# Strassen's seven half-size products for x times the weights in a graph network layer on one NeuronCore

## The chip, the cores and the metric

The kernel runs on one core of a Trainium2 chip. The metric is the device time of one launch in microseconds, the median of the runs shown. The engines are named as the profile names them: PE (TensorE), with its weight loads as PEld, DVE (VectorE), ACT (ScalarE), POOL (GpSimd) and SP (SyncE, which here only issues transfers).

## What is computed

Sixteen graphs of 512 nodes with 256 features each go through one layer of a graph network, all in float32:

```python
Xw = X @ Wv + bv
sj = Xw @ aw[:d, 0]
si = Xw @ aw[d:, 0]
e = leaky_relu(sj[:, None, :] + si[:, :, None] + ab[0], 0.2)
alpha_matrix = A * exp(e)
transition = alpha_matrix / (sum(alpha_matrix, -1) + 1e-12)
H, Xk = 0, X
for k in range(3):
    H = H + Xk @ Wk[k] + bk[k]
    Xk = einsum('bij,bjd->bid', transition, Xk)
out = layernorm(X + relu(H))
```

The kernel uses that the transition can be applied after the weights: H = x W0 + T (x W1 + T (x W2)) plus biases, with T the transition. So each graph needs x times three 256x256 matrices (and two score columns that carry Wv and aw), and T applied twice.

## The kernel before

A graph has four blocks of 128 nodes (NB = 4), and the 256 features are two tiles of 128 (KB = 2). To keep float32 accuracy each matmul operand is split into a high part, rounded to fp32r, and the low rest (`xT_hi`, `xT_lo`, `w_hi`, `w_lo`, `al_hi`, `al_lo`, `g2_hi`, `g2_lo`, `v_hi`, `v_lo`), and each product is three matmuls: hi*hi, hi*lo, lo*hi.

Per graph PE runs four stages. `products_a` (lines 371 to 373): x times W1 and W2 together, 512 columns, 4 blocks x 2 tiles x 3 = 24 matmuls into `ps_a`. `products_b` (lines 394 to 396): x times W0 and the two score columns, 258 columns, 24 matmuls into `ps_b`. `apply_1` (lines 421 to 425): alpha times x W2, 48 matmuls of 256 or 258 columns; the two columns of ones beside `g2_hi` give the row sums. `apply_2` (lines 436 to 438): alpha times v, 48 matmuls of 256 columns.

The order of each engine's work is written out by hand, and the engines meet by counting semaphores. PE's loop (line 502 of the source, two graphs in a turn) interleaves three graphs: the graph at g4 is in `apply_2`, the one at g4 + 4 in `apply_1`, the one at g4 + 8 in the products (a graph counts 4). One such round of PE is called a step below.

ACT copies `products_a` out of PSUM (`leave_a`, lines 553 and 554: `g2_hi` and `g1`), rounds x (`split_x`, 545), takes the exponentials (572), rounds alpha (`alpha_high`, 580) and v (`v_high`, 587), and does the layer norm (`deviation` 594, `normalise` 604) and the stores. DVE takes the low parts (`g2_low` 741, `split_x` 719, `alpha_low` 757, `v_low` 784), adds the bias to `products_b` (`leave_b`, 728), multiplies by the adjacency (`times_adj`, 751), divides by the row sums (`row_sums`, `invert`, `combine`, 765 to 778) and makes h and y (`hidden` 790, `residual` 802). POOL has the small layer-norm steps on two columns (`mean` 311, `norm` 319 to 328) and x's low part of two graphs at the start (303). SP issues the loads in a fixed order: x transposed (`load_xT`), the adjacency, the score row's turn through DRAM (`spread_si`), x. Inputs have two buffers each.

Of the kernel before, what the change touches and what calls it, by code (L numbers as in the profile page):

```python
# [33 lines left out]
P = 128  # L34
# [7 lines left out]
def build(nc, xT, adjT, x, WvT, a_bv, Wk, bk, si_row, out):  # L42
# [4 lines left out]
    assert NB == 4 and KB == 2 and STEPS == 3 and G % 2 == 0  # L47
    WA = 2 * D
    WB = D + 2
    SJ, SI = D, D + 1  # L50
    U1 = D + 2
    PAIR = NB // 2
    HALF = N // 2

# [10 lines left out]

    with ExitStack() as ctx:
# [16 lines left out]
        bias_parts = sb("bias_parts", [P, D + 2])  # L83
        warm_tile = sb("warm_tile", [P, D], F32R)
        ones = sb("ones", [P, P])
        bias_row = sb("bias_row", [P, WB])
        ident = sb("ident", [P, P])

        xT_in = [sb(f"xT_in{u}", [P, KB, N]) for u in range(PAR)]
        adj_in = [sb(f"adj_in{u}", [P, NB, N]) for u in range(PAR)]  # L90
        x_in = [sb(f"x_in{u}", [P, NB, D]) for u in range(PAR)]
        xT_hi = [sb(f"xT_hi{u}", [P, KB, N], F32R) for u in range(PAR)]
        xT_lo = [sb(f"xT_lo{u}", [P, KB, N], F32R) for u in range(PAR)]
        g0s = [sb(f"g0s{u}", [P, NB, WB]) for u in range(PAR)]
        g1 = [sb(f"g1_{u}", [P, NB, D]) for u in range(PAR)]
# [5 lines left out]
        alpha = sb("alpha", [P, NB, N])  # L101
        al_hi = [sb(f"al_hi{u}", [P, NB, N], F32R) for u in range(PAR)]
        al_lo = [sb(f"al_lo{u}", [P, NB, N], F32R) for u in range(PAR)]
        denom = sb("denom", [P, NB])
        rcp = [sb(f"rcp{u}", [P, NB]) for u in range(PAR)]
        v = [sb(f"v{u}", [P, NB, D]) for u in range(PAR)]
        v_hi = [sb(f"v_hi{u}", [P, NB, D], F32R) for u in range(PAR)]
        v_lo = [sb(f"v_lo{u}", [P, NB, D], F32R) for u in range(PAR)]
        h = sb("h", [P, NB, D])
        y = [sb(f"y{u}", [P, NB, D]) for u in range(PAR)]  # L110
# [14 lines left out]
        res = [sb(f"res{u}", [P, NB, D]) for u in range(PAR)]  # L125

        ps_a = ps("ps_a", [P, 2, WA])
        ps_b = ps("ps_b", [P, 2, 512])
        ps_u = ps("ps_u", [P, NB, 512])

# [10 lines left out]
        x_loaded = [sem(f"x_loaded{u}") for u in range(PAR)]  # L141
        stored = [sem(f"stored{u}") for u in range(PAR)]
# [12 lines left out]
        w12_ready = sem("w12_ready")  # L155

        xh_ready = sem("xh_ready")
        x_split = sem("x_split")
        wa_done = sem("wa_done")
        wb_done = sem("wb_done")  # L160
        g1_ready = sem("g1_ready")
# [33 lines left out]
        last_stored = sem("last_stored")  # L195

# [4 lines left out]
        LOOPED = 4 * (G - 2)  # L201

        @block.sync
        def _(sp):
            def load_xT(q, u, first=False):
                if not first:
                    sp.wait_ge(x_split, done(8 * q + 4 * u, -4))
                sp.dma_start(xT_in[u][:, :, :], xT_of[q, u]).then_inc(xT_loaded[u], 16)

            def load_adj(q, u, first=False):  # L210
                if not first:
                    sp.wait_ge(alpha_done, done(8 * q + 4 * u, -4))
                sp.dma_start(adj_in[u][:, :, :], adjT_of[q, u]).then_inc(adj_loaded[u], 16)

            def load_x(q, u, first=False):
                if not first:
                    sp.wait_ge(y_done, done(8 * q + 4 * u, -4))
                sp.dma_start(x_in[u][:, :, :].rearrange("p b d -> p (b d)"), x_of[q, u]).then_inc(x_loaded[u], 16)

            def load_w(k, cols, loaded):  # L220
                sp.dma_start(w_raw[:, :, cols], Wk[k].rearrange("(k p) n -> p k n", p=P)).then_inc(loaded, 16)

            load_w(1, slice(0, D), w1_loaded)
            load_w(2, slice(D, WA), w2_loaded)
# [784 lines left out]
```

## Time and profile before

| | |
|---|---|
| median of 3 runs | 337.18 us (336.97 to 337.56) |
| profiled execution | 337.06 us |
| its span, first to last instruction | 335.2 us |
| granted TensorE clock over the span | 0.997 |
| busy: PE / DVE / ACT / POOL | 98% / 78% / 64% / 21% |

A matmul's busy time in the profile is longer than its share of PE's time, since matmuls are pipelined and the records overlap. What a matmul costs PE is the distance between starts.

### The profile page before, as it was taken

To read this page: it belongs to the slowest core of one execution; us is meant where nothing else is said; L and a number is where in the kernel's file an instruction comes from. 1 tells how busy PE (TensorE), PEld (TensorE's weight loads), DVE (VectorE), ACT (ScalarE), POOL (GpSimd) and SP (SyncE) were. 2 spreads that over 40 slices of the span, in tenths; PEclk is the share of its full clock that TensorE was granted. 3 is DMA by queue.
4 is the path that set the end of the run, shared out by engine and by line. 5 is a ranking of instruction groups with operands and counts; after the bars stand their busy time and mean duration, and the time that the engine had idled before them with its cause. 6 is when DMAs were issued, how large, how long until landed. Compare 5 with 4: busy or idle time off the path is not lost.

```text
span 335.2 us, 7181 instructions
## 1 busy us (share of the span) xinstructions
PE 327.0 (98%) x2348; PEld 309.0 (92%) x2348; DVE 262.2 (78%) x623; ACT 213.4 (64%) x479; POOL 71.2 (21%) x139
## 2 busy tenths in 40 slices
PE   8999999999999999999999999999999999999991
PEld 7899999999899999989999899999989999898991
DVE  3687978779687886978789686887968789695975
ACT  3666268577574948657586665947657485765853
POOL 1202011303122050222304122040222204021133
PEclk9999999999999999999999999999999999999998
DMA  7736343424535143453424537243553424203013
GB/s 259 307 125 222 125 150 120 135 99 189 156 126 203 53 175 133 177 167 125 131 96 180 156 125 211 81 149 123 188 156 125 180 55 186 81 27 131 1 66 125
DMA packets 13487, 47.11 MB, mean 141 GB/s; under 512 B 1823, under 2 KB 3362, under 8 KB 11426
## 3 DMA queue, kind: packets, MB, share of 16 engines
q1 hardware_dynamic: 10754, 38.84, 33.8%
q10 hardware_dynamic: 2720, 8.13, 6.2%
q8 instruction: 5, 0.08, 0.1%
q14 instruction: 8, 0.07, 0.1%
HBM read 38.54 MB, written 8.42 MB: 140 GB/s over the span
## 4 chain that ended last, share of the span: by engine, by line
PE 93%; DMA 2%; POOL 1%; ACT 1%; issue 1%; DVE 0%; ACTq 0%; POOLq 0%; DVEq 0%
PE ps_u L421 9%; PE ps_a L372 9%; PE ps_a L373 9%; PE ps_a L371 9%; PE ps_u L425 9%; PE ps_u L423 8%; PE ps_u L437 8%; PE ps_u L436 8%; PE ps_u L438 8%; PE ps_b L396 4%; PE ps_b L394 4%; PE ps_b L395 4%; DMA wvT<-WvT_dram 2%; ACT res L594 1%; PE ps_u L394 1%
## 5 line engine op out<-in xcount | busy, mean ns | idle before, releaser
L438 PE MATMUL ps_u<-v_hi,al_lo 128*128 128x256 f32 x256 | 72.1, 282 | 0.0
L436 PE MATMUL ps_u<-v_hi,al_hi 128*128 128x256 f32 x256 | 72.0, 281 | 0.0
L437 PE MATMUL ps_u<-v_lo,al_hi 128*128 128x256 f32 x256 | 72.0, 281 | 0.0
L421 PE MATMUL ps_u<-g_hi,al_hi 128*128 128x258 f32 x240 | 68.2, 284 | 0.0
L425 PE MATMUL ps_u<-g_hi,al_lo 128*128 128x258 f32 x240 | 67.7, 282 | 0.0
L423 PE MATMUL ps_u<-g_lo,al_hi 128*128 128x256 f32 x240 | 67.5, 281 | 0.0
L553 ACT ACTIVATE g_hi<-ps_a 128x256 fp32r<-128x256 f32 x64 | 24.6, 385 | 50.4 <-PE ps_a L373 50.4
L751 DVE SCALAR_TENSOR_TENSOR alpha<-alpha,factors,adj_in 128x512 f32<-128x512 f32 x64 | 45.3, 749 | 12.7 <-ACT alpha L572 12.4
L372 PE MATMUL ps_a<-w_lo,xT_hi 128*128 128x512 f32 x124 | 49.2, 397 | 0.0
L371 PE MATMUL ps_a<-w_hi,xT_hi 128*128 128x512 f32 x124 | 49.0, 395 | 0.0
L373 PE MATMUL ps_a<-w_hi,xT_lo 128*128 128x512 f32 x124 | 49.0, 395 | 0.0
L437 PEld LDWEIGHTS ps_u<-v_lo,al_hi 128*128 128x128 f32 x256 | 48.3, 189 | 0.6
L436 PEld LDWEIGHTS ps_u<-v_hi,al_hi 128*128 128x128 f32 x256 | 48.3, 189 | 0.6
L438 PEld LDWEIGHTS ps_u<-v_hi,al_lo 128*128 128x128 f32 x256 | 48.0, 187 | 0.0
L741 DVE TENSOR_TENSOR g_lo<-ps_a,g_hi 128x256 fp32r<-128x256 f32 x64 | 27.0, 421 | 25.3 <-ACT g L554 25.3
L423 PEld LDWEIGHTS ps_u<-g_lo,al_hi 128*128 128x128 f32 x240 | 45.6, 190 | 0.6
L421 PEld LDWEIGHTS ps_u<-g_hi,al_hi 128*128 128x128 f32 x240 | 45.2, 188 | 0.9 <-issue 0.2
L425 PEld LDWEIGHTS ps_u<-g_hi,al_lo 128*128 128x128 f32 x240 | 45.4, 189 | 0.0
L604 ACT ACTIVATE res<-y,shift,rstd 128x256 f32<-128x256 f32 x60 | 32.6, 592 | 19.8 <-POOL shift L328 19.8
L572 ACT ACTIVATE alpha<-si_wide,g0s 128x512 f32<-128x512 f32 x60 | 41.8, 726 | 0.6 <-DMA si_wide<-si_row 0.6
L319 POOL TENSOR_SCALAR var_eps<-dev_sum 128x2 f32<-128x2 f32 x30 | 6.0, 201 | 166.2 <-ACT res L594 165.2
L580 ACT ACTIVATE al_hi<-alpha 128x1024 fp32r<-128x1024 f32 x32 | 34.0, 1063 | 8.9 <-DVE alpha L751 8.6
(110 smaller groups left out, 686.8 us busy)
## 6 DMA issues: line engine op xcount, KB each, us to landing
adj_in<-adjT_dram SPq DMA_DIRECT2D x16, 1024.0 KB, 4.8
x_in<-x_dram SPq DMA_DIRECT2D x16, 512.0 KB, 5.3
xT_in<-xT_dram SPq DMA_DIRECT2D x15, 512.0 KB, 6.0
out_dram<-res ACTq DMA_DIRECT2D x14, 512.0 KB, 2.7
si_wide<-si_row SPq DMA_DIRECT2D x15, 256.0 KB, 4.6
w_raw<-Wk_dram SPq DMA_DIRECT2D x3, 256.0 KB, 4.3
out_dram<-res SPq DMA_DIRECT2D x1, 512.0 KB, 2.6
xT_in<-xT_dram ACTq DMA_DIRECT2D x1, 256.0 KB, 4.1
```

The source lines that it names most:

```text
L371: nc.tensor.matmul(bank, xT_hi[u][:, k, rows], w_hi[:, k, 0:WA], start=k == 0, stop=False)
L372: nc.tensor.matmul(bank, xT_hi[u][:, k, rows], w_lo[:, k, 0:WA], start=False, stop=False)
L373: end = nc.tensor.matmul(bank, xT_lo[u][:, k, rows], w_hi[:, k, 0:WA], start=False, stop=k == KB - 1)
L421: nc.tensor.matmul(bank[:, 0:U1], al_hi[u][:, j, cols], g2_hi[u][:, j, :], start=j == 0, stop=False)
L423: nc.tensor.matmul(bank[:, 0:D], al_hi[u][:, j, cols], g2_lo[u][:, j, :], start=False, stop=False)
L425: end = nc.tensor.matmul(bank[:, 0:U1], al_lo[u][:, j, cols], g2_hi[u][:, j, :], start=False, stop=j == NB - 1)
L436: nc.tensor.matmul(bank, al_hi[u][:, j, cols], v_hi[u][:, j, :], start=j == 0, stop=False)
L437: nc.tensor.matmul(bank, al_hi[u][:, j, cols], v_lo[u][:, j, :], start=False, stop=False)
L438: end = nc.tensor.matmul(bank, al_lo[u][:, j, cols], v_hi[u][:, j, :], start=False, stop=j == NB - 1)
L572: nc.scalar.activation(alpha[:, b, :], ps_b[:, 0, :] if early else si_wide[:, :], ACT.Exp, scale=-0.8, bias=g0s[u][:, b, SJ:SJ + 1])\
L580: nc.scalar.activation(al_hi[u][:, rows, :], alpha[:, rows, :], ACT.Copy).then_inc(alh_ready, 2)
L751: nc.vector.scalar_tensor_tensor(alpha[:, b, :], alpha[:, b, :], factors[u][:, b, 0:1], adj_in[u][:, b, :], ALU.max, ALU.mult).then_inc(al ...
```

## The change

For graphs 2 to 14 the two stages `products_a` and `products_b` become one Strassen product (the form of Winograd with fifteen sums). x is cut into quarters by node half and feature tile, and the weights, now laid out as [2 feature tiles, 2 column halves, 386 columns], are cut by feature tile and column half: half 0 holds W1 and the first half of W0 with a score column, half 1 holds W2 and the second half of W0 with the other score column (386 = 256 + 130). Seven products M1 to M7, each of two blocks of 128 nodes by 386 columns, replace eight. Each is three matmuls (hi*hi, hi*lo, lo*hi), 42 for a graph. Graphs 0, 1 and 15 keep the old products.

The four sums of weight quarters (`t_raw`, `t_hi`, `t_lo`) are made once at the start on POOL. The four sums of x's quarters (`s_raw`) are made for each graph on POOL, rounded on ACT (`split_sums`) and have their low part taken on POOL. M1, M6, M7 and M4 go one after another into the same bank of `ps_a`, and ACT reads the bank between them (`snap_1`, `snap_2`, `snap_3`, `leave_c21`); M2, and M5 and M3, go into `ps_b`, and DVE adds what ACT read (`c11`, `c22`, `c12`). The bias is then added on POOL (`add_bias`), `g2_hi` is rounded on ACT and `g2_lo` taken on POOL; x's low part moves from DVE to POOL (`low_quarters`). Since the new tiles need room, `xT`, x, v, y and the result have one buffer where they had two.

The core of the diff:

```diff
+            def sum_x(g4, u):
...
+                one, two = slice(0, HALF), slice(HALF, N)
+                pool.wait_ge(xT_loaded[u], loads(g4, u))
...
+                nc.gpsimd.tensor_tensor(s_raw[:, 0, :], xT_raw[:, 0, two], xT_raw[:, 1, two], ALU.add)\
+                    .then_inc(s_summed, 1)
+                nc.gpsimd.tensor_tensor(s_raw[:, 2, :], xT_raw[:, 0, one], xT_raw[:, 0, two], ALU.subtract)\
+                    .then_inc(s_summed, 1)
+                pool.wait_ge(s_summed, fast(g4, 2))
+                nc.gpsimd.tensor_tensor(s_raw[:, 1, :], s_raw[:, 0, :], xT_raw[:, 0, one], ALU.subtract)\
+                    .then_inc(s_summed, 1)
+                pool.wait_ge(s_summed, fast(g4, 3))
+                nc.gpsimd.tensor_tensor(s_raw[:, 3, :], xT_raw[:, 1, one], s_raw[:, 1, :], ALU.subtract)\
+                    .then_inc(s_summed, 1)
...
+            def low_quarters(g4, u):
...
+                pool.wait_ge(xh_ready, done(g4, 4))
+                pool.wait_ge(s_summed, fast(g4, 4))
+                nc.gpsimd.tensor_tensor(xT_lo[u][:, :, 0:HALF], xT_raw[:, :, 0:HALF],
+                                        xT_hi[u][:, :, 0:HALF].bitcast(F32), ALU.subtract).then_inc(x_split, 2)
+                nc.gpsimd.tensor_tensor(xT_lo[u][:, 1, HALF:N], xT_raw[:, 1, HALF:N],
+                                        xT_hi[u][:, 1, HALF:N].bitcast(F32), ALU.subtract).then_inc(x_split, 2)
...
+            def low_sums(g4, u):
+                pool.wait_ge(sh_ready, fast(g4, 4))
+                nc.gpsimd.tensor_tensor(s_lo[u][:, :, :], s_raw[:, :, :], s_hi[u][:, :, :].bitcast(F32), ALU.subtract)\
+                    .then_inc(s_ready, 4)
...
+            def add_bias(g4, u, half, part):
...
+                source = c_two if part else c_one[u]
+                nc.gpsimd.tensor_tensor(g0s[u][:, rows, part, :], source[:, rows, D:CW],
+                                        bias_row[:, part:part + 1, :].to_broadcast([P, 2, PW]), ALU.add)\
+                    .then_inc(g0s_ready, 1)
...
+            def low_g2(g4, u, half):
...
+                rows = slice(2 * half, 2 * half + 2)
+                pool.wait_ge(g2h_ready, fast(g4, 4 - 2 * half))
+                nc.gpsimd.tensor_tensor(g2_lo[u][:, rows, :], c_two[:, rows, 0:D], g2_hi[u][:, rows, 0:D].bitcast(F32),
+                                        ALU.subtract).then_inc(g2_ready, 2)
```

POOL's step and its start (`sum_weights` is four sums of 386 columns, `low_weights` one instruction of 4 x 386):

```diff
+            sum_weights()
+            low_x(4, 1)
+            sum_x(8, 0)
+            low_quarters(8, 0)
+            low_weights()
+            low_sums(8, 0)
...
+            def step(g4, u, first=False, block_next=False, sums_ahead=True):
...
+                if first:
+                    sum_x(g4 + 12, 1 - u)
+                if block_next:
+                    low_x(g4 + 12, 1 - u)
+                else:
+                    low_quarters(g4 + 12, 1 - u)
+                    low_sums(g4 + 12, 1 - u)
+                if not first:
+                    norm(g4 - 4, 0)
+                if sums_ahead:
+                    sum_x(g4 + 16, u)
+                if not first:
+                    norm(g4 - 4, 1)
+                add_bias(g4 + 8, u, 0, 0)
+                low_g2(g4 + 8, u, 1)
+                add_bias(g4 + 8, u, 1, 0)
+                add_bias(g4 + 8, u, 1, 1)
+                add_bias(g4 + 8, u, 0, 1)
                 mean(g4, 0)
                 mean(g4, 1)
+                low_g2(g4 + 8, u, 0)
```

PE's products and its step:

```diff
+            def m1(g4, u, r):
...
+                three(ps_a[:, r, 0:CW], quarter(xT_hi[u], 0, 0, r), quarter(xT_lo[u], 0, 0, r), w_hi[:, 0, 0, :],
+                      w_lo[:, 0, 0, :], start=True).then_inc(m1_done, 2)
...
+            def m6(g4, u, r):
...
+                if r == 0:
+                    pe.wait_ge(s_ready, fast(g4, 4))
...
+                pe.wait_ge(snap1_ready, fast(g4, 2 * r + 2))
+                three(ps_a[:, r, 0:CW], combo(s_hi[u], 1, r), combo(s_lo[u], 1, r), t_hi[:, 1, :], t_lo[:, 1, :])\
+                    .then_inc(m6_done, 2)
...
+            def step(g4, u, fast_next=True):
...
+                both(m2, g4 + 8, u)
+                both(m6, g4 + 8, u)
+                both(m5, g4 + 8, u)
+                both(m7, g4 + 8, u)
+                apply_2(g4, u, 0)
+                both(m4, g4 + 8, u)
+                apply_2(g4, u, 1)
+                both(m3, g4 + 8, u)
+                apply_2(g4, u, 2)
+                apply_2(g4, u, 3)
+                apply_1(g4 + 4, 1 - u, 0)
+                apply_1(g4 + 4, 1 - u, 1)
+                apply_1(g4 + 4, 1 - u, 2)
+                if fast_next:
+                    both(m1, g4 + 12, 1 - u)
+                apply_1(g4 + 4, 1 - u, 3)
```

m5 waits for `c11`, m7 for `snap_2`, m4 for `snap_3`, m3 for `c22`. ACT's and DVE's parts:

```diff
+            def snap_1(g4, r):
+                act.wait_ge(m1_done, fast(g4, 2 * r + 2))
...
+                nc.scalar.activation(snap[r][:, :], ps_a[:, r, 0:CW], ACT.Copy).then_inc(snap1_ready, 2)
...
+                if fast_ahead:
+                    split_quarters(g4 + 16, u)
+                    split_sums(g4 + 16, u)
...
+                if snap_next:
+                    snap_1(g4 + 12, 0)
+                    snap_1(g4 + 12, 1)
+                factor(g4 + 8, u)
+                deviations(g4, 0)
...
+            def c11(g4, u, r):
+                dve.wait_ge(m2_done, fast(g4, 2 * r + 2))
+                dve.wait_ge(snap1_ready, fast(g4, 2 * r + 2))
+                nc.vector.tensor_tensor(c_one[u][:, r, :], ps_b[:, r, 0:CW], snap[r][:, :], ALU.add).then_inc(c11_done, 2)
...
+                row_sums(g4, u, 1)
+                invert(g4, u, 1)
+                combine(g4, u, 1)
+                c11(g4 + 8, u, 0)
+                c11(g4 + 8, u, 1)
                 v_low(g4, u, 0)
                 v_low(g4, u, 1)
+                times_adj(g4 + 4, 1 - u, 0)
+                c22(g4 + 8, u, 0)
+                c22(g4 + 8, u, 1)
+                hidden(g4, u, 0)
                 times_adj(g4 + 4, 1 - u, 1)
                 alpha_low(g4 + 4, 1 - u, 0)
+                c12(g4 + 8, u, 0)
+                c12(g4 + 8, u, 1)
+                turn_si(g4 + 8, u)
                 alpha_low(g4 + 4, 1 - u, 1)
+                for b in range(1, NB):
+                    hidden(g4, u, b)
+                for b in range(NB):
+                    residual(g4, b)
                 row_sums(g4 + 4, 1 - u, 0)
                 invert(g4 + 4, 1 - u, 0)
                 combine(g4 + 4, 1 - u, 0)
```

SP loads x transposed into the one buffer after POOL's `low_quarters` of the graph before (`x_split`), and x after the last `residual` of the graph before (`y_done`):

```diff
+                if xT_next:
+                    load_xT(q4, g4 + 16, u)
+                load_adj(q3, g4 + 12, 1 - u)
+                spread_si(g4 + 8)
+                load_x(q1, g4 + 4, 1 - u)
```

## Rows read from the trace of the kernel before

**Rows 1.** The page: span, busy time by engine, shares of the last chain.
```profile
span 335.2 us, 7181 instructions
PE 327.0 (98%) x2348; PEld 309.0 (92%) x2348; DVE 262.2 (78%) x623; ACT 213.4 (64%) x479; POOL 71.2 (21%) x139
PE 93%; DMA 2%; POOL 1%; ACT 1%; issue 1%; DVE 0%; ACTq 0%; POOLq 0%; DVEq 0%
```

**Rows 2.** Busy time by stretch, one graph's worth of the loop.
```profile
core 0: us, PE busy (x) PEld busy (x) DVE busy (x) ACT busy (x) POOL busy (x), PEclk, DMA share, GB/s
170.00:190.00 20.00, 20.00 (x146) 18.93 (x145) 16.19 (x39) 13.26 (x31) 4.39 (x8) 1.00 0.43 144
```

**Rows 3.** Timeline of PE (start us, us): starts that bound runs of equal matmuls.
```profile
170.41 0.39 PE L371 MATMUL ps_a<-w_hi,xT_hi 128*128 128x512 f32 x1
...
171.81 0.28 PE L436 MATMUL ps_u<-v_hi,al_hi 128*128 128x256 f32 x1
...
173.96 0.29 PE L436 MATMUL ps_u<-v_hi,al_hi 128*128 128x256 f32 x1
...
176.84 0.28 PE L394 MATMUL ps_b<-w_hi,xT_hi 128*128 128x258 f32 x1
```

**Rows 4.** Instructions by line, DVE and ACT: busy us, mean ns.
```profile
L728 DVE TENSOR_TENSOR g0s<-ps_b,bias_row 128x258 f32<-128x258 f32 x56 | 23.9, 427 | 5.9
...
L553 ACT ACTIVATE g_hi<-ps_a 128x256 fp32r<-128x256 f32 x64 | 24.6, 385 | 50.4 <-PE ps_a L373 50.4
L587 ACT ACTIVATE v_hi<-v 128x512 fp32r<-128x512 f32 x32 | 20.3, 634 | 4.9 <-DVE v L778 4.9
L580 ACT ACTIVATE al_hi<-alpha 128x1024 fp32r<-128x1024 f32 x32 | 34.0, 1063 | 8.9 <-DVE alpha L751 8.6 <-issue 0.2
```

**Rows 5.** Instructions by line, POOL's one wide form and its pow.
```profile
L324 POOL TENSOR_TENSOR rstd<-var_eps,minus_half 128x2 f32<-128x2 f32 x30 | 21.1, 703 | 4.8 <-POOL var_eps L319 2.4
L303 POOL TENSOR_TENSOR xT_lo<-xT_in,xT_hi 128x1024 fp32r<-128x1024 f32 x2 | 4.8, 2394 | 20.5 <-ACT xT_hi L545 20.5
```

**Rows 6.** One line's instructions each, POOL: ns min/median/max.
```profile
L311 POOL TENSOR_SCALAR minus_mean<-y_sum x30: 214/265/1222, 42.7 to 323.8; 128x2 f32<-128x2 f32 x30
...
L328 POOL TENSOR_TENSOR shift<-minus_mean,rstd x30: 196/320/1008, 45.9 to 327.3; 128x2 f32<-128x2 f32 x30
```

**Rows 7.** Timelines of DVE and POOL, two short POOL instructions beside wide DVE ones.
```profile
177.96 1.22 DVE L757 TENSOR_TENSOR al_lo<-alpha,al_hi 128x1024 fp32r<-128x1024 f32 x1
...
178.22 1.00 POOL L328 TENSOR_TENSOR shift<-minus_mean,rstd 128x2 f32<-128x2 f32 x1 [0.17 <-POOL rstd L324]
...
182.79 1.23 DVE L719 TENSOR_TENSOR xT_lo<-xT_in,xT_hi 128x1024 fp32r<-128x1024 f32 x1
...
182.94 1.14 POOL L311 TENSOR_SCALAR minus_mean<-y_sum 128x2 f32<-128x2 f32 x1 [0.43 <-DVE y L802]
```

**Rows 8.** Timelines of POOL and DVE, the first wide POOL instruction and DVE beside it.
```profile
12.67 2.38 POOL L303 TENSOR_TENSOR xT_lo<-xT_in,xT_hi 128x1024 fp32r<-128x1024 f32 x1 [10.82 <-ACT xT_hi L545]
...
13.83 0.43 DVE L728 TENSOR_TENSOR g0s<-ps_u,bias_row 128x258 f32<-128x258 f32 x1 [0.29 <-PE ps_u L396]
```

**Rows 9.** Instructions by line, DVE's forms with two operands from SBUF.
```profile
L751 DVE SCALAR_TENSOR_TENSOR alpha<-alpha,factors,adj_in 128x512 f32<-128x512 f32 x64 | 45.3, 749 | 12.7 <-ACT alpha L572 12.4
...
L757 DVE TENSOR_TENSOR al_lo<-alpha,al_hi 128x1024 fp32r<-128x1024 f32 x32 | 38.9, 1216 | 0.0
...
L802 DVE SCALAR_TENSOR_TENSOR y<-h,x_in 128x256 f32<-128x256 f32 x62 | 23.3, 411 | 0.1
...
L784 DVE TENSOR_TENSOR v_lo<-v,v_hi 128x512 fp32r<-128x512 f32 x32 | 20.6, 683 | 0.5 <-ACT v_hi L587 0.5
```

**Rows 10.** DMA issues: us from issue to landing.
```profile
xT_in<-xT_dram SPq DMA_DIRECT2D x15, 512.0 KB, 6.0
```

**Rows 11.** Timelines of DVE and PE at the start: graph 1's first product, and w's low part.
```profile
9.90 0.70 DVE L807 TENSOR_TENSOR w_lo<-w_raw,w_hi 128x516 fp32r<-128x516 f32 x1 [0.19 <-ACT w_hi L622]
...
16.90 0.28 PE L394 MATMUL ps_u<-w_hi,xT_hi 128*128 128x258 f32 x1
```

More of the change, by code:

```diff
@@ L378, in products_b @@
             def products_b(g4, u, b, start=False):
[L380 to L382 removed]
+                if g4 == 0 and b % 2 == 0:
                     pe.wait_ge(x_split, done(g4, b + 2))
@@ L746, in times_adj @@
+            def times_adj(g4, u, half):
                 dve.wait_ge(exp_done, done(g4, 2 * half + 2))
@@ L860, in _, with step @@
             combine(0, 0, 0)
-            def step(g4, u, prepare=True, split=True, x_loads=0, adj_loads=0):
-                g2_low(g4 + 4, 1 - u, 0)
+            g2_low(4, 1, 0)
+            row_sums(0, 0, 1)
+            invert(0, 0, 1)
+            combine(0, 0, 1)
+            g2_low(4, 1, 1)
+            v_low(0, 0, 0)
+            v_low(0, 0, 1)
+            g2_low(4, 1, 2)
+            times_adj(4, 1, 0)
+            g2_low(4, 1, 3)
+            times_adj(4, 1, 1)
+            dve.wait_ge(t_summed, 4)
+            hidden(0, 0, 0)
+            alpha_low(4, 1, 0)
+            c11(8, 0, 0)
+            c11(8, 0, 1)
+            hidden(0, 0, 1)
+            alpha_low(4, 1, 1)
+            c22(8, 0, 0)
+            c22(8, 0, 1)
+            hidden(0, 0, 2)
+            residual(0, 0)
+            hidden(0, 0, 3)
+            residual(0, 1)
+            c12(8, 0, 0)
+            c12(8, 0, 1)
+            turn_si(8, 0)
+            residual(0, 2)
+            residual(0, 3)
+            row_sums(4, 1, 0)
+            invert(4, 1, 0)
+            combine(4, 1, 0)
+            def step(g4, u):
                 row_sums(g4, u, 1)
@@ L937, in _ @@
-            v_low(LOOPED + 4, 1, 1)
+            for g in range(1, LOOP_FROM):
+                step(4 * g, g % 2)
+            with dve.Fori(4 * LOOP_FROM, 4 * LOOP_TO, PAIR4) as pair4:
+                step(pair4, 1)
+                step(pair4 + 4, 0)
+            for g in range(LOOP_TO, G - 3):
+                step(4 * g, g % 2)
+            TWO, ONE = LAST4 - 8, LAST4 - 4
+            row_sums(TWO, 1, 1)
+            invert(TWO, 1, 1)
+            combine(TWO, 1, 1)
+            leave_b(LAST4, 1, 0)
@@ new lines, in _ @@
+            leave_b(LAST4, 1, 1)
+            v_low(TWO, 1, 0)
+            v_low(TWO, 1, 1)
+            leave_b(LAST4, 1, 2)
+            times_adj(ONE, 0, 0)
+            leave_b(LAST4, 1, 3)
+            turn_si(LAST4, 1, blockwise=True)
+            g2_low(LAST4, 1, 0)
+            times_adj(ONE, 0, 1)
+            alpha_low(ONE, 0, 0)
+            hidden(TWO, 1, 0)
+            hidden(TWO, 1, 1)
+            alpha_low(ONE, 0, 1)
+            for b in range(2, NB):
+                hidden(TWO, 1, b)
@@ new lines, in _ @@
+            for b in range(NB):
+                residual(TWO, b)
+            times_adj(LAST4, 1, 0)
+            row_sums(ONE, 0, 0)
+            invert(ONE, 0, 0)
+            combine(ONE, 0, 0)
+            g2_low(LAST4, 1, 1)
+            row_sums(ONE, 0, 1)
+            invert(ONE, 0, 1)
+            combine(ONE, 0, 1)
+            v_low(ONE, 0, 0)
+            v_low(ONE, 0, 1)
+            g2_low(LAST4, 1, 2)
+            times_adj(LAST4, 1, 1)
+            g2_low(LAST4, 1, 3)
+            alpha_low(LAST4, 1, 0)
```

913 lines of the change are left out of this document (562 added, 351 removed).

## The prediction

> **What bounds the kernel now.** I read the page first: PE is busy for 98% of the span and makes 93% of the chain that ended last [rows 1]. Then the stretches: in the loop each 20.00 us hold 20.00 us of PE, while DVE has 16.2, ACT 13.3 and POOL 4.4 us of work [rows 2]. So PE is never idle there and a graph costs exactly its matmuls. Then PE's timeline, for what a matmul costs, which is the distance between starts and not the 0.28 or 0.39 us of the records. Six matmuls of 512 columns stand between 170.41 and 171.81 us, 0.2333 us each; 24 of 256 or 258 columns between 173.96 and 176.84 us, 0.1200 us each [rows 3]. A graph has 24 of the first and 24 + 48 + 48 of the second: 5.60 + 2.88 + 11.52 = 20.00 us, the period just read. The profiled execution took 337.06 us, 1.86 more than its span [rows 1] and 0.12 under the median 337.18; the sum below is made against 337.06.
>
> **What PE gains.** The change takes 24 x 0.2333 + 24 x 0.1200 = 8.48 us from a graph and gives it 42 matmuls of 386 columns. That width isn't in the trace. Its neighbours bound it at 0.1200 and 0.2333 us (5.0 to 9.8 us for 42, so from 3.4 us gained to 1.3 us lost). On the line between them, 130/256 of the way, it is 0.1776 us, and 42 cost 7.46; I take that, since columns are what separates the two neighbours. PE then needs 18.98 us a graph, 1.02 less. Thirteen graphs: 13.3 us. If nothing else came to bound a step, the time would be 323.8 us.
>
> **What DVE and ACT pay.** DVE loses four `g2_low`, about as long as `leave_b`, four `leave_b` at 0.427 and x's low part (some 1.2 us, as its like below), 4.6 us, and gains six additions of 386 columns out of PSUM. Scaled from 258 columns (0.427 us, [rows 4]) at most by the columns they take 0.64 each, 3.8 in all. So its 16.2 us [rows 2] become about 15.4. ACT loses eight copies at 0.385 and one rounding at 1.063 (4.1 us) and gains eight copies of 386 columns, between 0.385 and 0.634 each, near 0.5 (4.0), two roundings of 512 columns at 0.634 (1.3), and x's quarters and sums (about 1.0 + 1.06) [rows 4]: 13.3 becomes 16.5 of 18.98 us. Both fit. ACT works in order, though, and `snap_1`, for which PE's m6 waits, stands behind `split_sums`, which waits for POOL's `sum_x`: a late POOL reaches PE through ACT's queue.
>
> **What POOL pays.** POOL gets, for each graph, three instructions for x's quarters' and sums' low parts (512, 256 and 1024 elements a partition), four sums of 256, four `add_bias` of 260 and two `low_g2` of 512: 13 instructions, 4880 elements. The only wide one in the trace took 2.394 us for 1024 elements [rows 5]; one on two columns takes 0.20 us [rows 6]. Between these an element costs (2.394 - 0.20) / 1022 = 2.147 ns, so 0.75 us for 256, 1.30 for 512. The 13 take 13 x 0.20 + 4880 x 2.147 ns = 13.1 us. (With no fixed part, 2.338 ns an element, 11.4 us, the low bound.) Layer norm's own eight small instructions are two each of mean, variance, pow and shift, 2 x (0.2 + 0.2 + 0.70 + 0.2) = 2.6 us [rows 5, 6]. Waits of 0.17 us between dependent ones and 0.43 between the two means [rows 7] add 1.4. Together 17.1 us a graph, where 18.98 are to be had.
>
> **Whether it can have them.** This is the step that decides. Short POOL instructions, 0.20 us at best, sometimes take over 1 us [rows 6]. The timeline shows when: one issued at 178.22 ended at 179.22, just as DVE's `al_lo` of 177.96 to 179.18 ended; one issued at 182.94 ended at 184.08, as DVE's `xT_lo` of 182.79 to 184.02 ended [rows 7]. Both DVE instructions read two operands from SBUF. Where DVE reads one from PSUM (`g0s` at 13.83 us), it runs beside a wide POOL subtraction and takes the usual 0.43 us, POOL 2.38 [rows 8]. So a DVE instruction with two SBUF operands holds POOL off until it ends. The Trainium skill, page "SBUF — State Buffer", section "Who interferes with whom", says so too, and adds the other direction: a DVE instruction with two SBUF inputs and a GpSimd instruction that reads SBUF exclude each other, and whichever starts second fully blocks until the first has finished. The first half agrees with the 1.00 and 1.14 us just read; for the second no wide pair overlaps here, and by it DVE would lose as well, on the way to PE. The rule speaks against this change, and the sum below needs only the half that the rows show.
>
> In a step DVE has, of this kind, four `times_adj` at 0.749, two `alpha_low` at 1.216, two `v_low` at 0.683 and four `residual` at 0.411 [rows 9]: 8.4 us. `c11`, `c22`, `c12`, `combine` and `hidden` read PSUM and are free. Bounds on what the 8.4 cost POOL: nothing, if all fell beside POOL's waits and fixed parts; all of it, if none did. POOL streams for 10.5 of its 17.1 us, 61%. I see no reason for DVE to hit or to miss the streaming, so I take 61% of 8.4, 5.1 us: **POOL's cycle is 22.2 us, between 17.1 and 25.5**, against 20.00 now. Nor is POOL ever far ahead: `mean` waits for `residual` at the end of DVE's step, and only then come the next step's `low_quarters` and sums. `sum_x` waits for x's load besides, which now has one buffer, is issued when `low_quarters` ends and lands 6.0 us later [rows 10], while `low_sums` and the first `norm` fill only 2.4 + 1.4 us. That is up to 2.2 us more in POOL's cycle; I take none, since DVE's instructions use up that wait, and leave it to the range. SP's other queue-mates, the adjacency and the score row, keep their conditions and I cost them at nothing; the 20 us between two loads of a kind is their cover.
>
> **The ends.** At the start `sum_weights` (four sums of 386, 0.20 + 0.83 us each, 4.5 with the waits) comes ahead of graph 1's x low part (2.4 us). From w's rounding, after which DVE starts at 9.90, that gives 16.8 us, and PE wants it at 16.90 [rows 11]; DVE's two subtractions there push it over, and graph 0's alpha then meets POOL's sums. Between 0 and 4 us, I take 2. In the last stage no wide POOL work is left: nothing.
>
> **Sum.** POOL has its full load in 11 steps; in the last two the sums ahead are gone and PE sets 18.98. 337.06 + 11 x 2.2 - 2 x 1.02 + 2 = **361.2 us**. With a cycle of 21 us it is 348, with 23.5 about 375; the likeliest case by itself spans 346 to 385.
>
> **Rivals.**
> (a) POOL keeps up and PE stays the bound; it ends faster. The place is POOL's cycle, the price what DVE's 8.4 us cost it, and the point from which this case wins is a cycle of 20.0, a price under 2.9 us, a third of the 8.4. Against it: all 30 shifts have a median of 0.32 us where 0.20 would do [rows 6], in a kernel where POOL is mostly idle. For it: both sides are hand-ordered and may fall beside each other, and 39% of POOL's time is not streaming. At 18.98 us a step it gives 323.8, with 0 to 2 us at the start; with POOL unblocked but held for the load, 17.1 + 2.2 = 19.3 us, 337.06 - 11 x 0.7 - 2 + 1 = 328. Range 323 to 332. Chance 28%.
> (b) The price is near the break-even, 337 us within its 0.2%. Chance 6%.
> (c) No overlap at all: 25.5 us a cycle, 337.06 + 11 x 5.5 = 397, and DVE, blocked in its turn, brings `c11` and `c22` late, for which m5 and m3 wait. Chance 7%.
> (d) The change doesn't do what it says: 386 columns cost PE as much as 512. Then PE needs 21.3 us and 13 graphs give 337.06 + 17 = 354. Chance 2%.
>
> **How the numbers follow.** The forecast, 361 us, has 57%. Slower by over 0.2%, which is about what a measurement of this kernel can tell from no change, is the forecast, (c) and (d), 66%; faster is (a), 28%; the same is (b), 6%. The range must reach to (a), since leaving it out would leave 28%: 324 to 385 leaves out about the upper part of (c) and the tails, under 2 in 10.
>
> **What would show it.** Right: PE's busy share falls to about 85 to 90%, with waits before m6, m1 and `apply_1` for POOL (`s_lo`, `xT_lo`, `g2_lo`) or for ACT's `snap_1` behind `split_sums`. POOL is busy for most of each step, its 1024-element subtractions stretch beyond 2.4 us where DVE's `al_lo` or `alpha` run, or DVE's stretch beyond 1.22 and 0.75; a step takes about 22 us; the 386-column matmuls start 0.178 us apart. Wrong: POOL's and DVE's wide instructions overlap with their times of now, steps last 19 us and PE has no gaps; or the gaps of PE end with DMA, or with ACT while POOL is idle, which would name another cause.

## The result, and the profile after

The changed kernel takes 353.13 us (median; 352.26 to 353.92) against 337.08 before: a ratio of 1.0474, 95% interval 1.044 to 1.0509. Of the profiled execution the page's first lines and its chain that ended last:

```profile
span 350.7 us, 7386 instructions
PE 322.7 (92%) x2270; PEld 310.3 (88%) x2270; DVE 309.3 (88%) x584; ACT 253.8 (72%) x532; POOL 257.0 (73%) x314
PE 74%; DVE 17%; ACT 3%; issue 2%; POOL 2%; DMA 1%; POOLq 0%; DVEq 0%; ACTq 0%
```

Against [rows 1]: PE fell from 98 to 92% of the span, and 17% of the chain, where nothing was before, is now DVE's. POOL, from 21 to 73%, is hardly on the chain. The busy time by stretch, over 140 us of the loop (length, then PE, PEld, DVE, ACT and POOL; PEclk, DMA share, GB/s):

```profile
100.00:240.00 140.00, 129.69 (x917) 125.24 (x915) 133.63 (x230) 109.37 (x230) 119.25 (x139) 1.00 0.39 137
```

PE's waits in the same stretch, all of them (us in total, times, longest):

```profile
PE ps_u L691 <- DVE v_lo L1207: 10.3, 7, 1.5
```

And POOL's:

```profile
POOL var_eps L470 <- ACT res L941: 11.9, 7, 1.7
POOL g0s L446 <- DVE w_raw L1213: 2.5, 6, 0.4
POOL shift L479 <- POOL rstd L475: 2.4, 14, 0.2
POOL rstd L475 <- POOL var_eps L470: 1.2, 7, 0.2
```

A steady step lasts 20.97 us (from one graph's m2 to the next: 141.32, 162.29, 183.26 us, and so on). In it DVE is busy for 20.0 us, POOL for 17.9, ACT for 16.4. PE waits once in each step, before `apply_2(0)`, and for one thing: DVE's `v_low`. PE and DVE nowhere wait for POOL (ACT does, 0.5 us a step, for `shift`); POOL itself stands idle 2.2 us a step, waiting for ACT and DVE. Here is the place, in PE's timeline (start us, us):

```profile
187.44 0.34 PE L593 MATMUL ps_a<-t_hi,s_lo 128*128 128x386 f32 x1
189.25 0.39 PE L691 MATMUL ps_u<-v_hi,al_hi 128*128 128x256 f32 x1 [1.47 <-DVE v_lo L1207]
```

DVE's timeline there:

```profile
184.79 1.02 DVE L1151 TENSOR_TENSOR c_one<-ps_b,snap 128x386 f32<-128x386 f32 x2
185.72 3.48 DVE L1207 TENSOR_TENSOR v_lo<-v,v_hi 128x512 fp32r<-128x512 f32 x2
```

POOL's:

```profile
185.06 0.73 POOL L429 TENSOR_TENSOR xT_lo<-xT_raw,xT_hi 128x256 fp32r<-128x256 f32 x1
185.76 2.89 POOL L434 TENSOR_TENSOR s_lo<-s_raw,s_hi 128x1024 fp32r<-128x1024 f32 x1
```

And the chain that ended last, in order of time:

```profile
185.80 0.45 DVE v_lo L1207
186.25 0.06 issue
186.32 2.89 DVE v_lo L1207
189.21 0.04 issue
189.25 0.39 PE ps_u L691
```

`v_low`'s first half runs its usual 0.68 us and holds `low_sums` on POOL, issued 0.04 us behind it, off until 186.3: 2.89 instead of the 2.39 of [rows 5]. At the end of that instruction POOL gets its turn, and the second half of `v_low` has to wait until POOL has read all 1024 elements: 2.89 us instead of 0.68 [rows 9]. The pair takes 3.48 us, 2.2 more than the 1.28 that it needs. From 183.5, when `apply_1`'s last sums are there, DVE's way to `apply_2(0)` takes 5.7 us; PE has 24 matmuls of 386 columns to do meanwhile, 24 x 0.175 = 4.2 us. Without the 2.2 us DVE would be done first.

### The profile page after: what moved, and what is told of

Same layout as the page of the kernel before. It is cut to its first block, busy times and chain, and to the rows that moved or that the text cites. A ratio compares the mean times of both kernels' runs of the same rounds, so it can differ in the third digit from the quotient of the medians.

```text
span 350.7 us, 7386 instructions
## 1 busy us (share of the span) xinstructions
PE 322.7 (92%) x2270; PEld 310.3 (88%) x2270; DVE 309.3 (88%) x584; ACT 253.8 (72%) x532; POOL 257.0 (73%) x314
## 4 chain that ended last, share of the span: by engine, by line
PE 74%; DVE 17%; ACT 3%; issue 2%; POOL 2%; DMA 1%; POOLq 0%; DVEq 0%; ACTq 0%
DVE v_lo L1207 10%; PE ps_u L675 9%; PE ps_u L691 8%; PE ps_u L679 8%; PE ps_u L677 8%; PE ps_u L692 7%; PE ps_u L693 7%; PE ps_a L591 3%; PE ps_a L592 3%; PE ps_a L593 3%; PE ps_b L591 3%; PE ps_b L593 3%; PE ps_b L592 3%; DVE c_one L1151 2%; DVE alpha L1174 2%
## 5 line engine op out<-in xcount | busy, mean ns | idle before, releaser
L691 PE MATMUL ps_u<-v_hi,al_hi 128*128 128x256 f32 x240 | 68.9, 287 | 16.4 <-DVE v_lo L1207 16.4
L692 PE MATMUL ps_u<-v_lo,al_hi 128*128 128x256 f32 x240 | 67.7, 282 | 0.0
L693 PE MATMUL ps_u<-v_hi,al_lo 128*128 128x256 f32 x240 | 67.5, 281 | 0.0
L1174 DVE SCALAR_TENSOR_TENSOR alpha<-alpha,factors,adj_in 128x512 f32<-128x512 f32 x64 | 56.5, 922 | 3.7 <-ACT alpha L919 3.7
L1229 DVE SCALAR_TENSOR_TENSOR y<-w_raw,x_in 128x256 f32<-128x256 f32 x60 | 49.4, 870 | 0.9 <-ACT res L951 0.8
L470 POOL TENSOR_SCALAR var_eps<-dev_sum 128x2 f32<-128x2 f32 x30 | 9.8, 328 | 51.2 <-ACT res L941 50.0
L1180 DVE TENSOR_TENSOR al_lo<-alpha,al_hi 128x1024 fp32r<-128x1024 f32 x32 | 45.1, 1412 | 1.0 <-ACT al_hi L927 0.7
L1207 DVE TENSOR_TENSOR v_lo<-v,v_hi 128x512 fp32r<-128x512 f32 x30 | 44.1, 1510 | 0.5 <-ACT v_hi L934 0.5
L919 ACT ACTIVATE alpha<-si_wide,g0s 128x512 f32<-128x512 f32 x56 | 37.5, 727 | 0.0
L454 POOL TENSOR_TENSOR g_lo<-c_two,g_hi 128x512 fp32r<-128x512 f32 x26 | 36.3, 1398 | 0.0
L434 POOL TENSOR_TENSOR s_lo<-s_raw,s_hi 128x1024 fp32r<-128x1024 f32 x13 | 36.0, 2769 | 0.0
```

The source lines that it names most:

```text
L454: nc.gpsimd.tensor_tensor(g2_lo[u][:, rows, :], c_two[:, rows, 0:D], g2_hi[u][:, rows, 0:D].bitcast(F32), ALU.subtract).then_inc(g2_ready, 2)
L691: nc.tensor.matmul(bank, al_hi[u][:, j, cols], v_hi[:, j, :], start=j == 0, stop=False)
L692: nc.tensor.matmul(bank, al_hi[u][:, j, cols], v_lo[:, j, :], start=False, stop=False)
L693: end = nc.tensor.matmul(bank, al_lo[u][:, j, cols], v_hi[:, j, :], start=False, stop=j == NB - 1)
L919: nc.scalar.activation(alpha[:, b, :], ps_b[:, 0, :] if first else si_wide[:, :], ACT.Exp, scale=-0.8, bias=g0_of(g4, u)[:, b, 0, HD:HD + ...
L1174: nc.vector.scalar_tensor_tensor(alpha[:, b, :], alpha[:, b, :], factors[u][:, b, 0:1], adj_in[u][:, b, :], ALU.max, ALU.mult).then_inc(al ...
```

## The experiments

Theory 1: POOL's wide reads hold DVE off, and what costs time is the DVE instruction held off on PE's way. Theory 2: POOL's queue, its work and its waits, sets the step. Theory 3: DVE's chain from `apply_1` to `v_low` is too long in any case. The edits are shown shortened.

### v in PSUM

```
-  nc.vector.scalar_tensor_tensor(v[:, b, :], banks[:, b % 2, 0:D], ...)
+  nc.vector.scalar_tensor_tensor(ps_u[:, b, 0:D], banks[:, b % 2, 0:D], ...)
-  nc.vector.tensor_tensor(v_lo, v[:, rows, :], v_hi, ALU.subtract)
+  nc.vector.tensor_tensor(v_lo, ps_u[:, rows, 0:D], v_hi, ALU.subtract)
```


> v stays in PSUM: combine writes it in place over apply_1's sums, v_high and v_low read it there, for all graphs but the last two. v_low then has one SBUF operand instead of two; POOL's work is what it was. Theory 1 (the lock at v_low on PE's path): the pair of v_low takes 1.3 to 1.5 us beside POOL's 1024-element subtraction instead of 3.48, that subtraction 2.4 instead of 2.89, PE's stall before apply_2(0) of 1.6 us goes, a step takes 19.0 to 19.8 us instead of 20.97, the time is 333 to 340 us instead of 353. Theory 2 (POOL's cycle is the bound): the step stays within 0.3 us of 20.97, 350 to 354 us. Theory 3 (the chain apply_1, combine, c11, v_low is too long for PE's cover without any lock): the pair is short, but a stall of 1 us or more stays before apply_2(0), 345 to 350 us.

337.27 us, 15.9 less, a ratio to the kernel before of 1.0015 (1.0004 to 1.0027). The pair and the subtraction meet as before (`v_lo` at 176.89, `s_lo` at 176.95 us) and no longer hurt each other; DVE's timeline:

```profile
176.89 1.28 DVE L1211 TENSOR_TENSOR v_lo<-ps_u,v_hi 128x512 fp32r<-128x512 f32 x2
```

POOL's:

```profile
176.95 2.40 POOL L438 TENSOR_TENSOR s_lo<-s_raw,s_hi 128x1024 fp32r<-128x1024 f32 x1
```

No wait for `v_low` is left in the loop, a step takes 19.78 us instead of 20.97, and POOL has every instruction that it had. Theories 2 and 3 fall for the changed kernel. What PE still waits for is `al_lo`, the next DVE instruction with two SBUF operands on its way, about 0.5 us a step.

### The same subtraction later

```
-  low_sums(g4 + 12, 1 - u)
   norm(g4 - 4, 0)
+  low_sums(g4 + 12, 1 - u)
```


> The same instructions; only POOL's order differs: low_sums comes after the first norm of graph g-1 instead of before it, 2 us later in the step. Theory 1: v_low meets only norm's two-column instructions, its pair takes 1.3 to 1.8 us, the stall before apply_2(0) goes; the 1024-element subtraction meets times_adj and alpha_low instead, which have some 2 us before PE waits for them; step 19.2 to 20.2 us, 335 to 344 us. Theory 2: the same work on POOL and the same reads, so the cycle stays, 351 to 355 us. Theory 3: 345 to 352 us.

351.06 us: theory 1's number missed, theory 2's met, for a reason that is theory 1's. The stalls for `v_low` are gone from the steady steps, and eleven for `al_lo`, before `apply_1`, stand where the changed kernel had two, each up to 1.4 us (waits of PE in the whole run, us in total, times, longest):

```profile
PE ps_u L678 <- DVE al_lo L1183: 13.4, 11, 1.4
PE ps_u L694 <- DVE v_lo L1210: 3.0, 2, 2.4
```

DVE's timeline in one step:

```profile
171.25 2.87 DVE L1177 SCALAR_TENSOR_TENSOR alpha<-alpha,factors,adj_in 128x512 f32<-128x512 f32 x2
174.04 1.75 DVE L1183 TENSOR_TENSOR al_lo<-alpha,al_hi 128x1024 fp32r<-128x1024 f32 x1
```

The subtraction and the sums behind it now hold off `times_adj` (a pair of 1.50 us took 2.87) and `alpha_low` (1.22 took 1.75). Putting the read elsewhere moved the loss to the next instruction on the way; my 2 us of slack there were not enough.

`v_low` now has a shorter read between its halves, the 256 elements of `low_quarters` (DVE, then POOL):

```profile
166.39 1.89 DVE L1210 TENSOR_TENSOR v_lo<-v,v_hi 128x512 fp32r<-128x512 f32 x2
166.55 1.18 POOL L429 TENSOR_TENSOR xT_lo<-xT_raw,xT_hi 128x256 fp32r<-128x256 f32 x1
```

The pair takes 0.6 us more than its 1.28, where 1024 elements made it 2.2 more: the turns change at the ends of instructions, and the length of the read that comes between is the price.

### The same subtraction in four

```
-  tensor_tensor(s_lo[u][:, :, :], s_raw[:, :, :], s_hi[u][:, :, :], ALU.subtract).then_inc(s_ready, 4)
+  for q in range(QUADS):
+      tensor_tensor(s_lo[u][:, q, :], s_raw[:, q, :], s_hi[u][:, q, :], ALU.subtract).then_inc(s_ready, 1)
```


> low_sums as four instructions of 256 elements instead of one of 1024, in the same place. Theory 1: the engine that waits gets its turn at the end of the instruction that it waits for, so each half of v_low waits for 0.75 us at most and not for 2.2 us before the first: the pair takes 2.0 to 2.8 us instead of 3.48, the stall before apply_2(0) falls from 1.6 to 0.2 to 0.9 us, 337 to 346 us. Theory 2: POOL pays three more fixed parts of 0.2 us, a step is 0.6 us longer or the same, 353 to 360 us.

344.72 us and a pair of 2.2 us, inside theory 1's ranges, but not on the way that it gave: the pair no longer meets the four pieces. They take 4.18 us in all, and POOL is now busy for 19.4 of the 20.45 us of a step. So POOL's queue now delays the others, as in theory 2: ACT waits 3.2 us a step for POOL's `shift`, and DVE's `residual` 1.7 us for ACT. DVE's queue thus stands elsewhere against POOL's, and `v_low` meets `low_quarters` (DVE, then POOL):

```profile
222.61 2.22 DVE L1208 TENSOR_TENSOR v_lo<-v,v_hi 128x512 fp32r<-128x512 f32 x2
221.85 1.29 POOL L427 TENSOR_TENSOR xT_lo<-xT_raw,xT_hi 128x512 fp32r<-128x512 f32 x1
223.10 1.19 POOL L429 TENSOR_TENSOR xT_lo<-xT_raw,xT_hi 128x256 fp32r<-128x256 f32 x1
224.25 4.18 POOL L435 TENSOR_TENSOR s_lo<-s_raw,s_hi 128x256 fp32r<-128x256 f32 x4
```

Its first half waits for the end of the 512 elements, then the 256 have their turn, then the second half. PE's stall before `apply_2(0)` falls to 0.3 us a step, but a step is only 0.5 us shorter than in the changed kernel. So this run doesn't show what four pieces beside `v_low` would cost, and its time came into the range partly by luck.

### POOL writes, and reads nothing wide

```
-  nc.gpsimd.tensor_tensor(s_lo[u][:, :, :], s_raw[:, :, :], s_hi[u][:, :, :].bitcast(F32), ALU.subtract)
+  for part in (512, 512):
+      nc.gpsimd.memset(pad[:, 0:part], 0.0)      # each waits for the one before
+  nc.gpsimd.memset(s_lo[u][:, :, :].bitcast(F32), 0.0)
...
```


> POOL's thirteen wide instructions of a step (x's and g2's low parts, x's sums and their low parts, the bias additions) are left out; in their place memsets write the same tiles and a scratch tile, so long that POOL is busy for about as long in the same order. No wide POOL instruction of a step reads SBUF. Its loop is written out. Theory 1 in its general form (reads of both engines exclude each other): v_low 0.68, times_adj 0.75, alpha_low 1.22 and residual 0.41 us on average, as in the kernel before; no stalls; steps of 19.0 us; 323 to 328 us. Theory 2 (POOL's time and the waits around it, not its reads): 348 to 355 us. If writes exclude DVE's reads as reads do: 348 to 355 us too, but with DVE's instructions as long as in the changed kernel.

327.33 us, with next to nothing held off. PE is busy throughout (busy time of the same stretch, columns as above):

```profile
100.00:240.00 140.00, 139.89 (x1018) 137.91 (x1018) 108.81 (x262) 116.16 (x249) 95.06 (x255) 1.00 0.44 153
```

The mean ns of DVE's four forms with two SBUF operands, by line, beside [rows 9]:

| | before | after | POOL writes only | v in PSUM | v and h in PSUM |
|---|---|---|---|---|---|
| `v_low` | 683 | 1510 | 708 | 682 | 682 |
| `times_adj` | 749 | 922 | 753 | 936 | 901 |
| `alpha_low` | 1216 | 1412 | 1220 | 1411 | 1327 |
| `residual` | 411 | 870 | 417 | 867 | 411 |

Beside writes all four are as they were (the 708 of `v_low` holds its first pair, 1.95 us beside one of POOL's reads at the start; the median is 685). Two of this run's steps last 20.40 and 19.65 us instead of 19.0: ACT waits there for the store out of the one result buffer (2.7 us in the first), and PE's m7 for ACT. The memsets came out somewhat shorter than the work that they stand for (POOL 13.0 us a step, waits of 0.17 us not counted), so this run alone wouldn't exclude theory 2; the run with v in PSUM does.

### From the remaining stall on

The next five try whether theory 1 also tells where the rest goes. First DVE's order alone, in the changed kernel:

```
-  c12(g4 + 8, u, 0); c12(g4 + 8, u, 1); turn_si(g4 + 8, u); alpha_low(g4 + 4, 1 - u, 1)
+  alpha_low(g4 + 4, 1 - u, 1); c12(g4 + 8, u, 0); c12(g4 + 8, u, 1); turn_si(g4 + 8, u)
```


> Of the changed kernel only the order on DVE differs: the second alpha_low of a step comes ahead of the two c12 and turn_si instead of behind them, 1.2 us earlier. Theory 1 (v_low behind low_sums sets the step): the stall before apply_2(0) stays, since nothing ahead of v_low moves; step 20.9 to 21.0 us, 351 to 354 us. If the step were set by al_lo or by the sum of DVE's work: 340 to 348 us.

353.15 us, unchanged. Then the same with v in PSUM, and in a second run with an exponential moved on ACT besides:

```
   v_high(g4, u, 0)
+  exponential(g4 + 4, 1 - u, 0)
   snap_2(g4 + 8, 0)
   v_high(g4, u, 1)
   snap_2(g4 + 8, 1)
-  exponential(g4 + 4, 1 - u, 0)
```

> Run e1 (v in PSUM) with the second alpha_low ahead of c12 and turn_si. In e1 PE's last stall of a step, 0.5 us and a slower start, stands before apply_1's third source, for which al_lo comes last; its DVE queue reads times_adj 2.09 and alpha_low 1.75 us, stretched by POOL's sums. Theory 1, that every further loss is the lock on DVE's way to PE: that stall goes, steps fall from 19.78 to 19.0 to 19.3 us, 330 to 334 us, under both kernels. If e1's step is set by POOL's cycle (its POOL is busy for 18.5 of 19.78 us): it stays at 337.

> As e6, and ACT's first exponential of a step ahead of snap_2, in the 0.9 us in which ACT waits for m6; DVE's times_adj waits 1.0 us for ACT there. Theory 1: where e6 still has a stall for al_lo, times_adj starts 0.6 us earlier and it goes, 329 to 333 us; where e6 has none, no change against e6 within 0.5 us. If POOL's cycle sets the step: the same as e1, 337.

341.91 and 341.95 us: both slower than v in PSUM alone, my expectation missed by 8 us. The two `alpha_low`, now back to back, meet two of POOL's sums and take 3.43 us instead of 2.43, and `hidden(1)` behind them comes late for PE (6.6 us in ten waits). In the first of the two, DVE, then POOL:

```profile
186.70 3.43 DVE L1184 TENSOR_TENSOR al_lo<-alpha,al_hi 128x1024 fp32r<-128x1024 f32 x2
186.30 1.07 POOL L421 TENSOR_TENSOR s_raw<-s_raw,xT_raw 128x256 f32<-128x256 f32 x1
187.45 1.59 POOL L424 TENSOR_TENSOR s_raw<-xT_raw,s_raw 128x256 f32<-128x256 f32 x1
```

The 0.6 us that ACT gave back in the second run went to the same cause: `times_adj` started at 181.15 instead of 181.69 us and the pair took 2.37 us instead of 1.74, since POOL's `s_lo` ran until 182.3. Both ended at about 183.4.

So the next two put `hidden(1)` ahead as well, in the kernel of the first:

```
   alpha_low(g4 + 4, 1 - u, 1)
+  hidden(g4, u, 1)
   c12(g4 + 8, u, 0)
```

In the second of these, on POOL:

```
-  add_bias(g4 + 8, u, 1, 1); add_bias(g4 + 8, u, 0, 1)
+  tensor_tensor(g0s[u][:, :, 1, :], c_two[:, :, D:CW], bias_row[:, 1:2, :].to_broadcast([P, NB, PW]), ALU.add)
```


> As e6, and hidden of block 1 ahead of c12 and turn_si as well. In e6 PE's stall of 0.7 us (with its slower start 0.9) stands before apply_1(1), for hidden(1), which has its input 10 us earlier and waits only in DVE's queue; POOL's first add_bias waits for the same hidden, 0.47 us. Theory 1: the stall goes, unless the stretched pair of alpha_low (3.44 us) keeps the 0.3 us before apply_1's third source; step 19.2 to 19.6 us instead of 20.31, 329 to 334 us. Theory 2, for the kernels with v in PSUM (POOL's queue, busy or in its own 0.17 us waits for all but 0.5 us of each step, is now the bound): the step stays at 19.7 or more, 336 us or more.

> As e8, with the two add_bias on c_two (260 elements each) as one POOL instruction of 520 elements: POOL has one fixed part of 0.2 us less and waits once for both. Theory 1: within 1.5 us of e8, in either direction, by what the instruction now meets. Theory 2: a step 0.2 us shorter than e8, 2 to 3 us in all.

337.47 and 337.41 us: theory 1's 329 to 334 us missed, theory 2's number again, but not POOL's queue: taking 0.3 us a step off it (1.41 us for one `add_bias` of 520 elements instead of 1.72 for two) gave nothing, and POOL then waits 0.4 us a step for DVE's `residual`. PE's one wait is 0.5 us a step, before m5, for DVE's `c11` (the first of the two, 100 to 240 us):

```profile
PE ps_b L595 <- DVE c_one L1155: 3.6, 7, 0.5
```

The busy time of one step, in the same run, points to the bound:

```profile
168.88:188.73 19.85, 19.36 (x141) 18.91 (x140) 19.05 (x37) 16.18 (x35) 18.78 (x22) 1.00 0.42 145
```

DVE is busy for 19.05 of 19.85 us, where its own work is 14.9 (108.81 us in 140, at the 19.15 us that a step of the run with memsets takes on average). If DVE is the bound, it has to be held off less, whatever the order.

### v and h in PSUM

```
-  nc.vector.scalar_tensor_tensor(h[:, b, :], ps_u[:, b, 0:D], rcp, g0s, ALU.mult, ALU.add)
-  nc.vector.scalar_tensor_tensor(y_t[:, b, :], h[:, b, :], 0.0, x_in, ALU.max, ALU.add, accum_out=y_sum)
+  nc.vector.scalar_tensor_tensor(ps_u[:, b, 0:D], ps_u[:, b, 0:D], rcp, g0s, ALU.mult, ALU.add)
+  nc.vector.scalar_tensor_tensor(y[u][:, b, :], ps_u[:, b, 0:D], 0.0, x_in, ALU.max, ALU.add, accum_out=y_sum)
...
   hidden(g4, u, 0)
   times_adj(g4 + 4, 1 - u, 1)
+  residual(g4, u, 0)
...
```


> Both v and h stay in PSUM for the graphs of the loop (h is written in place, residual reads it there); y alternates between two SBUF tiles, so that residual needn't wait for the layer norm before it and can follow hidden; the second alpha_low stands ahead of c12 as in e6. In e8 DVE itself is busy for 19.1 of 19.85 us, 15.2 of it its own work and 3.9 us of being held off. Of that, residual's four instructions hold 4 x 0.45 us. Theory 1 (DVE, held off by POOL's reads, is the bound): residual 0.41 to 0.45 us each, DVE at 17.2 to 17.6 us a step, steps 19.0 to 19.4 us, 328 to 333 us, under both kernels. Theory 2 (POOL's queue, 18.9 of 19.85 us busy, is the bound): POOL loses only what residual held off of its add_bias, under 1 us; steps 19.5 us or more, 333 us or more.

> As e10, and ACT's first exponential ahead of snap_2 as in e7, where the 0.6 us that times_adj started earlier went to the subtraction of s_lo that was still running. Theory 1: the same again, within 1 us of e10; better by up to 4 us only if e10's steps still end with DVE waiting for ACT.

330.87 us, 0.9822 of the kernel before (0.9806 to 0.9838), and 331.89, 1.0 more, with ACT's order changed too. The first is faster than both kernels, with all of POOL's thirteen wide instructions in it (busy time of the same stretch):

```profile
100.00:240.00 140.00, 140.00 (x1018) 138.62 (x1017) 112.76 (x257) 115.97 (x251) 119.82 (x154) 1.00 0.44 149
```

PE is busy for all of the 140 us, as in [rows 2], but a step takes 19.05 us and not 20.00. DVE is busy for 15.2 us of it, less than the 17.2 to 17.6 that I expected, and POOL for 16.4 where it was 18.8: both are held off less.

> As e10 in its order and with its two tiles for y, but h goes through SBUF as in the changed kernel, so that residual has two operands from SBUF again. It tells the two parts of e10 apart. Theory 1 (what e10 won is residual no longer held off by POOL's reads): residual takes 0.6 to 0.9 us again instead of 0.41, DVE is the bound or close to it, steps 19.4 to 19.9 us, 333 to 338 us. If the order alone did it: within 0.7 us of e10, 330.2 to 331.6 us.

```
-  return ps_u[:, b, 0:D] if in_step(g4) else h[:, b, :]
+  return h[:, b, :]
-  pe.wait_ge(y_done if in_step(g4 - 4) else h_done, done(g4, b - 3))
+  pe.wait_ge(h_done, done(g4, b - 3))
```

335.24 us, steps of 19.56, `residual` at 677 and 767 ns (one mean for each of y's two tiles), as theory 1 had it. So of the 6.6 us between 337.47 and 330.87 the order and y's second tile gave 2.2, and h's place in PSUM 4.4.

## Why the prediction was right in time, and not in place

**The sum.** 361.2 us was forecast and 353.13 measured, inside 324 to 385 and inside 346 to 385, the likeliest case's own range; slower had 66%. The mechanism named, DVE and POOL excluding each other, is the one. Where it sits is not.

**The step that failed** is "POOL's cycle is 22.2 us", with its premise "the sum below needs only the half that the rows show". The half left out, in which DVE is the one held off, carries most of the price. In a steady step DVE loses 5.1 us (20.0 against 14.9) and POOL 2.2 (17.9 against the 15.7 of the prediction's work without its waits), where I had charged POOL 5.1 and DVE nothing. POOL's queue was not the bound of the changed kernel: it waits 2.2 us a step for others. PE's waits, which I expected for POOL (`s_lo`, `xT_lo`, `g2_lo`) or for ACT's `snap_1`, were for `v_low` in the loop, and for `v_low` and `alpha_low` in the first 80 us. And the place, one pair of instructions behind one POOL subtraction, could have been looked for in the order of the code. Both queues set out from `residual`'s end: POOL has `mean`, `low_g2` and `low_quarters` ahead of `low_sums` (182.2 to 185.8 us), DVE two `invert`, four `combine` and two `c11` ahead of `v_low` (181.6 to 185.7).

What the Trainium skill ("SBUF — State Buffer", "Who interferes with whom") says of both directions now has its row: 2.89 us for a DVE instruction of 0.68 beside a POOL read, 682 ns when one operand comes from PSUM, 708 beside POOL's writes. I had weighed it, and kept the second half out of the sum for want of a row; it should have been a rival with a place.

**The terms.** PE's was right: six matmuls of 386 columns between 180.78 and 181.83 us, 0.175 us each, where 0.1776 was interpolated. With next to nothing held off the kernel takes 327.3, where 323.8 plus 0 to 2 for the start was forecast; the two long steps of that run are 2.0 us of it.

```profile
180.78 0.34 PE L591 MATMUL ps_a<-w_hi,xT_hi 128*128 128x386 f32 x1
...
181.83 0.29 PE L675 MATMUL ps_u<-g_hi,al_hi 128*128 128x258 f32 x1
```

ACT's 16.5 us measured 16.4, DVE's 15.4 measured 14.9, a POOL instruction of 256, 512 and 1024 elements 0.74, 1.30 and 2.40 us where 0.75, 1.30 and 2.39 were worked out. x's load, for which up to 2.2 us stayed in the range, costs next to nothing: it lands in 3.2 us (median), and POOL's first sum waits for it once in the whole run, 0.8 us.

The step was sized at 22.2 and measures 20.97, so eleven steps cost 10.7 us and not 24.2. The start was undersized, 2 us of 0 to 4: by PE's m2 of graph 2 the changed kernel is 4.4 us behind the run with memsets (37.49 against 33.09 us), and in it `v_low`'s first pair takes 4.10 us, behind two of POOL's wide instructions. The two errors oppose each other; with a step of 20.97 the sum would have said 347.7. The twelve steps from the m2 of graph 2 to that of graph 14 (287.76 us) take 250.3 us, 10.3 more than twelve of 20.00; the other 5 of the 15.4 us lost in the profiled executions (352.45 against 337.06 us) fall outside them. That 361.2 came within 8.1 us of the result is in part luck.

**One more loss** was not forecast. One step, between the m2 of 55.99 and of 80.03 us, takes 24.0 us (the steps on either side, 18.5 and 19.35, are short, so the three together are no longer than three steady ones). PE stalls in it for 0.8, 0.6 and 1.6 us, and after the last the granted clock falls (PE's timeline, then busy time with the columns as above, PEclk third from the end):

```profile
72.36 0.58 PE L675 MATMUL ps_u<-g_hi,al_hi 128*128 128x258 f32 x1 [1.40 <-DVE al_lo L1180]
```

```profile
70.00:72.00 2.00, 0.95 (x6) 0.75 (x6) 1.87 (x4) 1.87 (x5) 1.60 (x4) 1.00 0.93 381
72.00:76.00 4.00, 3.64 (x18) 3.64 (x19) 4.00 (x9) 3.11 (x6) 3.51 (x5) 0.57 0.51 152
```

A mean of 0.57 is near the lower of the two levels, 1.2 of 2.4 GHz; fifteen matmuls from 72.36 to 75.73 us stand 0.22 us apart instead of 0.12, 1.6 us in all. The regular stalls of the later steps, 1.6 us once in 21, left it at 1.00. What draws the line between them wasn't tried.

**The rivals.** (a), PE stays the bound, is what the last experiments reach when DVE's operands come from PSUM: 330.87 us, in the 323 to 332 that it was given. It was a matter of the other engine's operands, not of falling beside each other. (b), (c) and (d) had nothing for them: 353 us, a step of 20.97 us, 386 columns at 0.175 us.

## What to carry to other kernels

Before moving work to GpSimd, list VectorE's instructions with two SBUF operands and ask of each which wide GpSimd read can stand in front of it, and who waits for it: the length of that read is the price, paid on VectorE's side too. Reordering either queue mostly moves the loss to the next such instruction; reading one operand from PSUM, where the value was just computed there, removes it. A total over a step (8.4 us of such VectorE instructions here; the two engines lost 5.1 and 2.2 us) says how much is at stake, not who pays; that is read from the order of the two queues at the point that another engine waits for.

## What the runs showed of the hardware

- The two engines change turns at the ends of single instructions, even between two back-to-back halves of one job: 0.68 us of `v_low`, all of POOL's 1024 elements, then the other half. With a read of 256 elements between the halves the pair takes 1.89 us instead of 3.48.
- An instruction that is held off shows no idle time ahead of it: it is recorded as long, with the engine busy. A DVE that is 96% busy, as in the kernel with 337.47 us, can be 15 us of work and 4 of standing still in a step of 19.85; the mean of a form against its mean in a quiet stretch tells.
- VectorE subtracts 512 elements in 682 ns with one operand in PSUM and in 683 with both in SBUF, so the move to PSUM costs it nothing.
